# Rows of the product that spreads routing probabilities, and the place of the routing scores in four mixtures of experts

**Profiler page.** One profiled execution on the slowest core, in us unless ns is written; L12 is line 12 of the kernel. 1 busy time (PEld: TensorE's weight loads), 2 busy tenths in 40 slices (PEclk: granted clock), 3 DMA queues, 4 the chain that ended last, 5 costly groups with the idle time before them and its releaser, 6 DMA issues. The chain is left out here.

```text
span 1749.3 us, 36355 instructions
## 1 busy us (share of the span) xinstructions
PE 1590.5 (91%) x14184; PEld 1298.5 (74%) x14184; DVE 1109.2 (63%) x2577; ACT 957.7 (55%) x1574; POOL 506.2 (29%) x498
## 2 busy tenths in 40 slices
PE   4899999977998898798999999976889999999977
PEld 3788888866885466686788888855668888888866
DVE  6777777745447653546677667745466676666645
ACT  3566666644544443542666666644345667655643
POOL 2222222205547520352222222004443233332012
PEclk9999999997999899899999999977999999999968
DMA  4111111005520112231111111003111111100020
GB/s 153 41 42 42 41 41 41 2 2 169 161 70 12 43 54 91 67 86 51 52 52 53 52 52 52 2 25 108 35 36 37 37 37 37 37 1 1 2 64 29
DMA packets 40480, 87.99 MB, mean 50 GB/s; under 512 B 7720, under 2 KB 28248, under 8 KB 37112
## 3 DMA queue, kind: packets, MB, share of 16 engines
q1 hardware_dynamic: 38120, 78.96, 14.2%
q0 software_dynamic: 2192, 6.72, 1.4%
HBM read 85.20 MB, written 0.46 MB: 49 GB/s over the span
## 5 line engine op out<-in xcount | busy, mean ns | idle before, releaser
L268 POOL TENSOR_TENSOR C<-area,C 128x750 fp32r<-128x750 f32 x96 | 173.9, 1831 | 363.8 <-ACT C L1182 363.8
L1238 ACT ACTIVATE area<-P 125x448 f32<-125x448 f32 x384 | 204.0, 542 | 98.0 <-PE P L708 96.4
L620 PE MATMUL P<-C,ws 128*128 128x500 f32 x864 | 216.9, 400 | 13.2 <-POOL C L268 12.6
L620 PEld LDWEIGHTS P<-C,ws 128*128 128x128 f32 x864 | 159.0, 191 | 49.3 <-issue 20.1
L1731 DVE COPY area<-P 125x448 f32<-125x448 f32 x192 | 119.6, 623 | 101.8 <-PE P L708 101.2
L620 PE MATMUL P<-ws,C 128*125 128x256 f32 x1152 | 145.9, 284 | 3.0 <-DVE flags L1586 1.8
L620 PEld LDWEIGHTS P<-ws,C 128*125 128x125 f32 x1152 | 138.3, 186 | 11.7 <-issue 7.5
L726 PE MATMUL P<-area,v 125*32 125x112 f32 x4608 | 143.3, 265 | 2.1 <-ACT hT L1249 2.1
L687 PE MATMUL P<-K,Qm 32*112 32x500 f32 x1728 | 137.6, 415 | 7.6 <-DVE v L1680 4.1
L726 PEld LDWEIGHTS P<-area,v 125*32 125x32 f32 x4608 | 107.2, 111 | 42.8 <-issue 16.8
L1680 DVE COPY v<-P 125x512 f32<-125x512 f32 x144 | 94.0, 686 | 46.9 <-PE P L726 24.4
(11 more groups left out here) (294 smaller groups left out, 3140.5 us busy)
## 6 DMA issues: line engine op xcount, KB each, us to landing
area<-in_ctxT SPq DMA_DIRECT2D x24, 1500.0 KB, 6.6
wu<-in_up SPq DMA_DIRECT2D x37, 256.0 KB, 3.1
wu<-in_up SPq DMA_DIRECT2D x36, 192.0 KB, 3.0
maskf<-in_mask SPq DMA_DIRECT2D x16, 328.1 KB
wd<-in_down SPq DMA_DIRECT2D x37, 128.0 KB, 2.1
win<-in_wo SPq DMA_DIRECT2D x4, 512.0 KB, 4.2
wd<-in_down SPq DMA_DIRECT2D x18, 96.0 KB, 2.0
maskraw<-in_mask SPq DMA_DIRECT2D x8, 187.5 KB
```

The source lines that it names most:

```text
L268: nc.gpsimd.tensor_tensor(C[:, 1, o, c0:c0 + NCTX // 2], ctxT[:, o, c0:c0 + NCTX // 2], C[:, 0, o, c0:c0 + NCTX // 2].bitcast(F32), ALU.su ...
L620: ins = nc.tensor.matmul(out, w(wi, k), x(xi, k), start=first and j == 0, stop=last and j == 2)
L1238: nc.scalar.activation(PT[0:CT, p % 2, g, 0:4 * PR], P[TURN[g]][0:CT, 0:4 * PR], ACT.Copy).then_inc(sem("pt_act"), 1)
```

**Timings so far.**

| what | value |
|---|---|
| time, median of 3 runs | 1747.86 us (1744.43 to 1750.6) |
| the profiled execution | 1751.14 us, its span 1749.3 us |
| TensorE matmuls | 1590.5 us busy, 91% of the span, 14184 instructions |
| VectorE | 1109.2 us busy, 63% |
| ScalarE | 957.7 us busy, 55% |
| GpSimd | 506.2 us busy, 29% |
| granted TensorE clock, 403 to 432 us (first mixture, beginning) | 0.78 |
| granted TensorE clock, 432 to 532 us (first mixture, the rest) | 1.00 |

**Task.**

```python
    def _L1_ffn_ref(x, w_router, we1, we3, we2, ws1, ws3, ws2):
        ...
        xt = x.reshape(T, D)
        probs = jax.nn.softmax(xt @ w_router, axis=-1)
        top_w, top_i = jax.lax.top_k(probs, TOP_K)
        top_w = top_w / jnp.sum(top_w, axis=-1, keepdims=True)
        cw = jnp.zeros((T, E), xt.dtype).at[jnp.arange(T)[:, None], top_i].add(top_w)
        g = jax.nn.silu(jnp.einsum('td,edh->teh', xt, we1)) * jnp.einsum('td,edh->teh', xt, we3)
        g = g * cw[:, :, None]
        moe_out = jnp.einsum('teh,ehd->td', g, we2)
        shared = jax.nn.silu(xt @ ws1) * (xt @ ws3) @ ws2
        k = TOP_K
        out = shared / (k + 1) + moe_out * (k / (k + 1))
        return out.reshape(B, S, D)
    ...
    x = x + jnp.tanh(g_ffn[1]) * _L1_ffn_ref(_layernorm(x, axis=-1), L1_ffn_w_router, L1_ffn_we1, L1_ffn_we3, L1_ffn_we2, L1_ffn_ws1, L1_ffn_ws3, L1_ffn_ws2)
```

**Patch.** The tiles of the spreading product grow from 64 to 128 partitions; the added rows are zero. On VectorE the routing is cut in two: scores and ranks come before the first unit's activations in every mixture, the weights before those of the second unit (before those of the first where no unit is shared). They came before the third and the fourth unit in the first two mixtures, before the first in the third, and before the second in the fourth. ScalarE's part of the routing moves ahead of the first silu in every mixture.

```diff
-        pick64 = sb("pick64", [64, 16], F32R)
+        picks = sb("picks", [128, 16], F32R)
...
-        pair_pick = mix("pair_pick", [64, 8 * 128], F32R)
-        pT = mix("pT", [64, NB * NQ], F32R)
+        pair_pick = mix("pair_pick", [128, 8 * 128], F32R)
+        pT = mix("pT", [128, NB * NQ], F32R)
...
-                        pick = pick64[:, e:e + 1].broadcast_to([64, 128])
+                        pick = picks[:, e:e + 1].broadcast_to([128, 128])
...
                 for c in range(N):
-                    if c == min(first, 2):
+                    if c == 0:
                         routing()
                     if l == 3 and c >= first:
                         spread_out(c)
...
-            def routing_weights(l):
+            def routing_ranks(l):
...
                 step(V.tensor_tensor(L(4), L(0), top8[:, :, K - 1:K].broadcast_to([128, TT, E]), ALU.is_equal))
                 step(V.tensor_reduce(s4(11), L(3), AX.X, ALU.add))
                 step(V.tensor_scalar(s4(12), s4(11), -1.0, float(K), ALU.mult, ALU.add))
+
+            def routing_weights(l):
+                E, K, U, per = (MOE[l][k] for k in ("E", "K", "U", "per"))
...
                 step(V.memset(lg[:, 8, :, :], 1.0))
                 for t in range(TT):
                     last = V.tensor_tensor_scan(lg[:, 5, t, 0:E], lg[:, 8, t, 0:E], lg[:, 4, t, 0:E], 0.0, ALU.mult, ALU.add)
...
-                    step(V.tensor_tensor(pick64[:, :], ident[0:64, 0:16], ident[0:64, 32:48], ALU.add))
+                    step(V.tensor_tensor(picks[:, :], ident[:, 0:16], ident[:, 32:48], ALU.add))
                     V.tensor_copy(pair_pick[:, :].rearrange("p (e n) -> p e n", e=16),
-                                  pick64[:, :].bitcast(F32).rearrange("p (e o) -> p e o", o=1).broadcast_to([64, 16, 64]))
+                                  picks[:, :].bitcast(F32).rearrange("p (e o) -> p e o", o=1).broadcast_to([128, 16, 64]))
...
                 for c in range(N):
-                    if c == min(first, 2):
+                    if c == 0:
                         routing_scores(l)
-                    if c == min(first, 3):
+                        routing_ranks(l)
+                    if c == min(first, 1):
                         routing_weights(l)
                     if c == first:
                         probability_rows()
```

More of the change, by code:

```diff
@@ L1877, in routing_weights, with L, s4 @@
                 step(V.tensor_scalar(s4(12), s4(11), -1.0, float(K), ALU.mult, ALU.add))
+            def routing_weights(l):
+                E, K, U, per = (MOE[l][k] for k in ("E", "K", "U", "per"))
+                def L(j):
+                    return lg[:, j, :, 0:E]
+                def s4(j):
+                    return sm[:, j, :]
                 step(V.memset(lg[:, 8, :, :], 1.0))
```

**Effect.** The kernel now needs 1.5% less time.

| | before | after |
|---|---|---|
| time, median (4 runs each) | 1746.78 us (1744.43 to 1750.6) | 1722.59 us (1719.43 to 1724.0) |
| profiled execution, its span | 1751.14 us, 1749.3 us | 1723.88 us, 1722.1 us |

The ratio after to before is 0.9847, with a 95% interval of 0.9825 to 0.987: the change saves 22.7 to 30.6 us.

What follows compares the result with a forecast made beforehand. The prediction held that TensorE bounds the mixtures, its products back to back past the routing. It summed 15 + 7 + 2.5 + 1.5 = 26 us saved, so 1722 us, with a range of 1711 to 1737 us.

Steps and rivals of the forecast that it cites:

- the earlier routing: Routing moved into idle time at the start of a mixture: 7 us in the first, 2.5 second, 1.5 fourth, none third.
- The rival by which the wait or the broadcast picks cost and not the rows: Semaphore wait or broadcast picks cost the 0.30 us; early scores delay first units: about 1754 us; only slower overall given, 0.02.
- The change of rows: TensorE, spreading product: each change from 128 rows to 64 and back costs 0.30 us, vanishing with 128 rows.
- All 52 of them on the path: Of 56 spreading products four stand behind a wait; the other 52 save 0.28 to 0.30 us each, about 15 us.
- The routing of the first mixture: TensorE's 5.01 us wait for weights goes, 1.35 us for copies stays, clock returns perhaps 2 us: about 7 us.
- The routing of the second mixture: The 4.56 us wait before the first down product goes, but the first units are delayed: about 2.5 us net.
- The third and fourth mixtures' routing: Third keeps its order; in the fourth about half of a 2.47 us wait goes with earlier ranks, summed as 1.5 us.

**Why the prediction was right in its total, and where its steps missed.**

The prediction said 1722 us, from 15 us for the rows of the spreading product (the one product of each unit that spreads the routing probabilities over 128 partitions) and 11 us for the earlier routing; the kernel took 1722.59 us. The main cause of the gain is the number of rows. With the 128 rows alone and the routing in its old place the kernel took 1727.28 us against 1747.53 us before (ratio 0.9895, interval 0.9867 to 0.9923). With the new order alone and 64 rows it took 1736.39 us (ratio 0.9941, interval 0.9919 to 0.9964). The steps were off by 0.2 to 3 us each and mostly in the same direction, and what they missed went again in an overlap of the two parts and in the stages between the mixtures (both below). So that the sum came within 1 us is partly luck. The rival by which the wait or the broadcast picks cost and not the rows, and the scores delay the first units by more than they save, fell in both halves: the picks and the wait stayed as they were in the run with the rows alone, and the order alone saved about 10 us by its ratio.

**The change of rows, right in kind, too small in size.** The prediction read 0.30 us for each spreading product from the two gaps around it, and held that TensorE pays for going from 128 rows to 64 and back. It does. With 128 rows the distance of two spreading products fell from 4.26 to 3.86 us, whether the order was changed or not; a second product of 64 rows behind the first added only 0.18 us, so it is the change that costs and not the product. The size was 0.39 us, as the mean over the steady part of the first mixture: the prediction stopped its sum at the start of the first down product, and those six products took another 0.1 us longer behind a 64-row product (1.31 us against 1.22 us). Such a cost is read from one product to the next of its kind, not from the gaps beside it. The Trainium skill's page "TensorEngine Tiling (Array Packing)" lists, under "Tiling Modes" (Available Configurations), tilings of 64 and of 32 rows beside the full array, and says there (Key Properties) that changing the mode drains TensorE. The traces are in keeping with it: a 64-row product among 128-row ones cost 0.39 us each time here, and one of 96 rows nothing. That the 64-row product runs in another mode is an inference; no row of a trace names the mode.

**All 52 of them on the path: wrong in the fourth mixture.** The prediction charged every mixture in full. With the rows alone the first three mixtures became 8.8, 5.5 and 3.3 us shorter, together as much as 45 products at 0.39 us, but the fourth only 0.4 us, where eight products at 0.39 us would be 3.1 us. There a unit goes back and forth between VectorE and ScalarE, because the probabilities scale the input too, and that chain takes 4.90 us a unit in the later units, before the change as after it. TensorE at 4.26 us had been living on a lead over it, which ended in waits of 1.59 and 2.64 us at the last two groups of down products only. At 3.86 us it uses up the lead sooner, and in the whole change it also waits 0.44 to 0.54 us in each of the last three units. The larger price and the missing eight cancel in part: 18.0 us over the four mixtures with the rows alone, against 15 us forecast.

**The routing of the first mixture: mechanism right, one new wait missed.** The prediction took away the 5.01 us wait for the weights, kept the 1.35 us for the copies and gave 2 us back from the clock, 7 us in all. The wait went; the 1.35 us stayed. The granted clock behind the first spreading product, 0.70 over 7 us before, was 1.00 after (a mix of 1.2 and 2.4 GHz, then 2.4 GHz throughout): TensorE had stood still for 5.01 us ahead of the drop before, and no longer did. But GpSimd issues four indirect transfers there, at about 1.3 us each, ahead of the weights that the sixth unit's up products need. It did so before, too, and while TensorE stood still for the routing this cost nothing; now TensorE arrives earlier and waits 2.57 us. With the order alone the first mixture became 5.5 us shorter, not 7, and that wait was 1.95 us.

**The routing of the second mixture: the size right for its beginning only, the account wrong.** The prediction took the 4.56 us wait at the first down product as gone, less the delay of the first units, 2.5 us net. The stretch up to the first spreading product did become 2.6 us shorter (29.5 to 26.9 us). But TensorE's waits in it fell only from 9.1 to 8.2 us: the one long wait turned into two of 2.80 and 2.43 us for VectorE, whose routing now runs in between. The rest goes with the granted clock of that stretch, which rose from 0.79 to 0.88, and TensorE was busy 1.7 us less there for the same 77 products. This split differs from run to run of the same order. With the order alone the waits were 7.3 us, the clock 0.85 and the stretch 26.7 us; with the new order and 96 rows the waits were 7.3 us, the clock 0.79 as before and the stretch 27.5 us, so there nearly all of the gain is less waiting. No run changed the clock alone. With the order alone the second mixture was 5.1 us shorter in all, twice the forecast. By the trace the further part lies behind the first spreading product, where the clock was 0.65 over 6.8 us before and 1.00 over 6.8 us with the order alone.

**The third and fourth mixtures' routing: right in kind.** The third keeps its order and was 0.2 us longer with the order alone, which is less than the 0.6 us by which it differs between the whole change and the same with 96 rows. The fourth was forecast at 1.5 us, with half of a 2.47 us wait for the ranks gone. With the order alone that wait was 0.38 us, and the mixture became 2.3 us shorter.

In the traces the two parts add up to 30.7 us over the mixtures (18.0 and 12.7 us), and both together give 29.1 us, so they hardly overlap. The span fell by 27.2 us only, as the stages between the mixtures took 1.9 us longer; their work did not change and their length varies from execution to execution. The profiled execution with the rows alone shows how much: its span was 27.2 us shorter, too, of which 9.2 us lie outside the mixtures, and it was the fastest of four.

**What to carry to other kernels.**

Look for a lone small product among full ones: if it reads 64 rows, measure the distance between two of its kind. Here padding with zero rows removed 0.39 us for each such product at no cost, as the padded product, with the same number of columns, takes 0.20 us like its neighbours, and 96 rows were enough. And before charging a saving on the busiest engine in every stage, look for a chain between the other engines whose period is near its own or already longer and hidden by a lead (4.90 us against 4.26 us here), and for work on a third engine that hid behind a wait which is about to go.

**What was not expected of the hardware.**

A product of 96 rows between products of 128 costs no more than one of 128, and one of 64 rows does: 3.86 us a unit against 4.26 us. In the trace the stationary tile of the 64-row product is loaded 0.29 us after the product ahead of it started, and the one of 128 rows together with the product ahead.

The time of an execution of one kernel goes with its mean granted clock, and the spread can be larger than what a change gives. Ten runs of the kernel with the new order and 64 rows had spans from 1727.9 us, at a mean clock of 0.958, to 1747.5 us, at 0.948: 19.6 us, where the order itself saved about 10 us. The traces show it in unchanged stages: the stretch between the third and the fourth mixture took 442.0 us at 0.98 before, and 438.1 us at 0.99 with 128 rows and the old order.

```profile
1242.00:1684.00 442.00, 420.21 (x4224) 348.22 (x4224) 283.81 (x709) 260.06 (x409) 130.31 (x126) 0.98 0.09 29
```

```profile
1219.30:1657.40 438.10, 415.75 (x4225) 344.88 (x4225) 283.51 (x709) 260.35 (x409) 129.99 (x126) 0.99 0.08 29
```

So a difference of a few microseconds in one profiled span belongs to a change only if it lies in the stages that the change touches.
